# A fused transformer kernel: first integer FFN product on raw integers with a split input, last sample's FP4 tail in halves

### Which function is being tuned?

```python
def dequant(q, scales):                       # one group: the scale is one number per column
    return (q.astype(float32) - 128.0) * scales
h = layernorm(x) * ln_gamma + ln_beta
y = silu(h @ dequant(fc1_q, fc1_scales) + fc1_bias)      # fc1: 128 -> 512
z = y @ dequant(fc2_q, fc2_scales) + fc2_bias            # fc2: 512 -> 128
...
def fp4_quant_dequant(x):                     # blocks of 16 along the last dimension
    scale = maximum(max(abs(x_block)) / 6, 1e-12)
    return nearest_of_grid(x_block / scale) * scale
h = silu(fp4(x) @ fp4(w_gate).T) * (fp4(x) @ fp4(w_up).T)   # 128 -> 352
out = x + layernorm(fp4(h) @ fp4(w_down).T)                 # 352 -> 128
```

### Which lines change?

The first integer product: the weights stay the integers `q - 128`, now kept as fp32r, and their scales move into the `scale` operand of the SiLU that reads the product. The input `hT` is split into `x1h` (a cast to fp32r on GpSimd, `split_h`) and `x1l` (`hT - x1h`, `rest_h`, for samples 5 and 7 on GpSimd and for the six others on VectorE), and each fp32 product becomes two fp32r products that add up in PSUM. The multiplication of the weights by their scales and its load leave.

The last sample's FP4 rounding, transposes, output product, sum of squares, inverse root, addition and store are each done in two halves of 256 tokens (`part(n)`: n = 7 and n = 8 are the halves of sample 7).

Layout: PSUM banks and the order of the lists are new from about the sixteenth attention step on, and steps that more than one engine can do are dealt out anew. On VectorE, behind the attention blocks: 21 sets of statistics in place of 18, two copies of `z` in place of five, no copy of `q` in place of two, four scalings `scale_h` in place of three, no `rescale_x` in place of one, and one and a half `rescale_h` in place of one.

```diff
+        def part(n):
+
+            return (n, 0, C) if n < NB - 1 else (NB - 1, (n - NB + 1) * 2, (n - NB + 1) * 2 + 2)
...
                 if k == 0:
-                    pool.wait_ge(s["ffn_in"], 64)
+                    pool.wait_ge(s["ffn_in"], 48)
                     ins = pool.tensor_scalar(w1f[:], q1_sb[:], -128.0, None, ALU.add)
                 elif k == 1:
-                    pool.wait_ge(s["w1f_step"], 1)
-                    ins = pool.tensor_tensor(w1f[:], w1f[:], s1_sb[:], ALU.mult)
...
+            def split_h(n):
+
+                pool.wait_ge(s["hT_ready"], n + 1)
+                if n < 2:
+                    pool.wait_ge(s["h_done"], (STEPS - 1 + n) * K)
+                else:
+                    pool.wait_ge(s["h1_done"], (n - 1) * K)
+                pool.tensor_copy(x1h[n % 2][:], hT[n % 2][:]).then_inc(s["hh_ready"], 1)
+
+            def rest_h(n, **by):
+                pool.wait_ge(s["hh_ready"], n + 1)
+                after(pool, by)
+                pool.tensor_tensor(x1l[n % 2][:], hT[n % 2][:], x1h[n % 2][:].bitcast(F32), ALU.subtract)\
+                    .then_inc(s["hl_ready"], 1)
...
-                act.activation(y[n % 2][:, k, :], bank[B_F[n][k]][:], ACT.Silu, bias=vec_sb[:, 2 + k:3 + k])\
+                act.activation(y[n % 2][:, k, :], bank[B_F[n][k]][:], ACT.Silu, bias=vec_sb[:, 2 + k:3 + k],
+                               scale=vec_sb[:, 8 + k:9 + k])\
                    .then_inc(s["silu_done"], 1)
...
             def fc1(n, k, **by):
                 if k == 0:
-                    pe.wait_ge(s["hT_ready"], n + 1)
+                    pe.wait_ge(s["hl_ready"], n + 1)
                     if n == 0:
-                        pe.wait_ge(s["w1f_step"], 2)
+                        pe.wait_ge(s["w1f_step"], 1)
                 freed(by)
-                pe.matmul(bank[B_F[n][k]][:], w1f[:, k * P:(k + 1) * P], hT[n % 2][:], start=True, stop=True)\
-                  .then_inc(s["h1_done"], 1)
+                w = w1f[:, k * P:(k + 1) * P]
+                pe.matmul(bank[B_F[n][k]][:], w, x1h[n % 2][:], start=True, stop=False)
+                pe.matmul(bank[B_F[n][k]][:], w, x1l[n % 2][:], start=False, stop=True).then_inc(s["h1_done"], 1)
...
+                m, a, b = part(n)
+                for c in range(a, b):
                     for i in range(3):
-                        last = pe.matmul(bank[B_O[n]][:, c * P:(c + 1) * P], hqT[n % 2][i][0:JW[i], c * P:(c + 1) * P],
+                        last = pe.matmul(bank[B_O[n]][:, c * P:(c + 1) * P], hqT[m % 2][i][0:JW[i], c * P:(c + 1) * P],
                                          wdT[0:JW[i], i, :], start=(i == 0), stop=(i == 2))
                 last.then_inc(s["o_done"], 1)
...
-            gated(6, 0); gated(6, 1); round_h(5); lift_h(5); gated(6, 2); gated(6, 3); peak_h(6); scales_h(6)
-            invert_h(6); divide_h(6); gated(7, 0); magic_h(6); round_h(6); gated(7, 1); lift_h(6); gated(7, 2)
-            gated(7, 3); peak_h(7); scales_h(7); invert_h(7); divide_h(7); magic_h(7); round_h(7); lift_h(7)
-            rescale_h(7, hq_done=7); add_o(2, res_whole=3); add_o(3, res_whole=4); add_o(4, res_whole=5)
-            add_o(5, res_whole=6); add_o(6, res_whole=7); add_o(7, res_whole=8)
...
+            round_h(6); lift_h(6); gated(7, 0); gated(7, 1); add_o(3, res_whole=3); peak_h(7); scales_h(7)
+            invert_h(7); divide_h(7); gated(7, 2); magic_h(7); round_h(7); lift_h(7); gated(7, 3); peak_h(8)
+            scales_h(8); invert_h(8); divide_h(8); magic_h(8); round_h(8); lift_h(8); rescale_h(8, hq_done=8)
+            add_o(4, res_whole=2); add_o(5, res_whole=6); add_o(6, res_whole=8); add_o(7, res_whole=7)
+            add_o(8, res_whole=7)
```

More of the change, by code:

```diff
@@ L39, with sandwich @@
 LAST = STEPS - NB
[L40 to L58, removed]
+B_A = (4, 6, 4, 5, 7, 5, 5, 3)
+B_H = (6, 4, 5, 7, 5, 7, 6, 6)
+B_F = ((0, 1, 5, 1), (0, 1, 2, 1), (2, 1, 7, 6), (7, 4, 1, 6), (1, 6, 5, 6), (5, 1, 4, 1), (3, 2, 7, 1), (2, 3, 7, 6))
+B_Z = (6, 6, 2, 7, 6, 5, 3, 6)
+B_Y = (6, 2, 2, 5, 6, 7, 2, 6)
+B_E = (7, 1, 5, 0, 6, 1, 0, 1)
+B_R = (7, 1, 2, 0, 6, 1, 2, 1)
+B_I = (1, 7, 5, 6, 5, 7, 0, 0)
+B_S = (7, 2, 0, 0, 6, 7, 3, 7)
+B_Q = (6, 4, 6, 7, 2, 7, 1, 4)
+B_G = ((6, 5, 4, 5), (4, 7, 0, 7), (6, 3, 0, 5), (1, 2, 0, 3), (5, 5, 1, 6), (7, 2, 7, 4), (1, 3, 6, 2), (4, 5, 7, 1))
+B_U = ((3, 1, 6, 3), (3, 2, 5, 4), (0, 5, 3, 2), (3, 5, 6, 1), (3, 2, 4, 2), (4, 6, 1, 2), (2, 4, 5, 1), (3, 1, 0, 3))
+B_T = ((4, 7, 4), (6, 1, 7), (4, 6, 5), (3, 2, 3), (3, 1, 1), (1, 5, 4), (2, 7, 2), (3, 1, 3), (1, 0, 1))
+B_O = (4, 7, 5, 2, 6, 4, 2, 3, 1)
+B_W = (2, 6, 5)
+B_V = 4
+def sandwich(nc, x, wa, wo, w1, w2, vb, wri, vecs, q1, q2, s2, wgu, wd, out):
     with ExitStack() as ctx:
@@ L212, in spread, with hidden, per_block @@
             return t[:, 0:blocks].unsqueeze(2).broadcast_to([P, blocks, QB])
+        def part(n):
+            return (n, 0, C) if n < NB - 1 else (NB - 1, (n - NB + 1) * 2, (n - NB + 1) * 2 + 2)
+        def hidden(t, n):
+            _, a, b = part(n)
+            return t[:, a * INNER:b * INNER]
+        def per_block(t, n):
+            _, a, b = part(n)
+            return t[:, a * HB:b * HB]
         def vec(n, col):
@@ L260, in _ @@
                 sp.dma_start(wos, wo[i]).then_inc(s["wo_in"], 16)
[L262 to L265, removed]
+            for n in range(NB + 1):
+                m, a, b = part(n)
+                sp.wait_ge(s["o_added"], n + 1)
+                sp.dma_start(out[m, a * P:b * P].rearrange("(c p) d -> p c d", p=P),
+                             tok(row(res, m))[:, a:b, :]).then_inc(s["out_sent"], 16)
+            sp.wait_ge(s["out_sent"], 16 * (NB + 1))
         @block.gpsimd
@@ L433, in inv_o @@
                 pool.wait_ge(s["sqo_done"], n + 1)
-                rsqrt(veo[:, n, :], rso[:, n, :], *mean_sq(n, acco, mvo, summed), EPS).then_inc(s["rso_ready"], 1)
+                m, a, b = part(n)
+                src, scale = mean_sq(m, acco, mvo, summed)
+                step(pool.tensor_scalar(veo[:, m, a:b], src[:, a:b], scale, EPS, ALU.mult, ALU.add))
+                pool.tensor_tensor(rso[:, m, a:b], veo[:, m, a:b], nhalf[:, 0:b - a], ALU.pow).then_inc(s["rso_ready"], 1)
+            def split_h(n):
[10 more added lines that the diff above has]
+                    .then_inc(s["hl_ready"], 1)
             def over(ap):
@@ L499, in _ @@
[L499 to L508, removed]
@@ L666, in _, with square @@
                 slot(t)
-            def square(n, src, acc, done):
-                for c in range(C):
+            def square(n, src, acc, done, a=0, b=C):
+                for c in range(a, b):
                     o = slice(c * P, (c + 1) * P)
@@ L822, in copy_h @@
             def copy_h(n, i, **by):
+                m, a, b = part(n)
+                o = slice(a * P, b * P)
                 act.wait_ge(s["t_turned"], n * 3 + i + 1)
-                need(act, "o_done", n - 1)
+                need(act, "o_done", m - 1)
                 if n < 2 and i == 0:
@@ L898, in _ @@
+            copy_h(5, 0); copy_h(5, 1); square_o(3); silu_g(7, 0); silu_g(7, 1); copy_h(5, 2); square_o(4)
+            silu_g(7, 2); copy_h(6, 0); copy_h(6, 1); copy_h(6, 2); square_o(5); silu_g(7, 3); copy_h(7, 0)
+            copy_h(7, 1); copy_h(7, 2); square_o(6); square_o(7); copy_h(8, 0); copy_h(8, 1); copy_h(8, 2)
+            square_o(8)
         @block.tensor
@@ L1132, in turn_hq @@
                 freed(by)
-                for c in range(C):
+                m, a, b = part(n)
+                for c in range(a, b):
                     last = pe.transpose(bank[B_T[n][i]][0:JW[i], c * P:(c + 1) * P],
-                                        hb[n % 2][:, c * INNER + i * P:c * INNER + i * P + JW[i]], ident[:])
+                                        hb[m % 2][:, c * INNER + i * P:c * INNER + i * P + JW[i]], ident[:])
                 last.then_inc(s["t_turned"], 1)
@@ new lines, in _ @@
+            down(26, 3); up(27, 2); out1(29); k(30); up(27, 3); k(31); up(28, 0); v(30); down(27, 0); up(28, 1)
+            out2(25); down(27, 1); turn_a(0, kv_done=31); in2(26); down(27, 2); v(31); down(27, 3); wo_(30)
+            turn_a(1, kv_done=32); wo_(31); up(28, 2); out2(26); down(28, 0); in1(30); up(28, 3); in2(27)
+            down(28, 1); up(29, 0); down(28, 2); in1(31); up(29, 1); down(28, 3); turn_a(2, a_added=1); out1(30)
+            up(29, 2); down(29, 0); out2(27); up(29, 3); down(29, 1); in2(28); down(29, 2); up(30, 0)
@@ new lines, in _ @@
+            turn_h(0, a_added=2); down(29, 3); up(30, 1); turn_a(3, x1_ready=31); out1(31); up(30, 2); down(30, 0)
+            up(30, 3); down(30, 1); out2(28); down(30, 2); up(31, 0); down(30, 3); up(31, 1); in2(29)
+            turn_h(1, a_added=3); up(31, 2); turn_a(4, x1_ready=32); down(31, 0); up(31, 3); fc1(0, 0, hg_done=127)
+            down(31, 1); fc1(0, 1, hg_done=128); down(31, 2); fc1(0, 2, a_added=4); down(31, 3); out2(29)
```

(91 more changed lines are left out.)

351 lines of the change are left out of this document (153 added, 198 removed).

### What does the profiler show before the change?

How to read it: one execution, slowest core, us unless ns; L and a number is a source line. 1 busy time by engine, 2 the same in 40 slices (tenths; PEclk the granted TensorE clock), 3 DMA queues, 4 the chain that set the end, 5 groups by cost and what they waited for, 6 DMA issues and landing times.

```text
span 630.8 us, 8557 instructions
## 1 busy us (share of the span) xinstructions
PE 573.4 (91%) x2315; PEld 349.4 (55%) x2315; DVE 526.5 (83%) x1657; ACT 519.0 (82%) x1046; POOL 384.5 (61%) x461
## 2 busy tenths in 40 slices
PE   4689999999999999999999999999999977667984
PEld 2246656655655655556655566656555545345674
DVE  7886878778678678889889777769999999999994
ACT  3879899899899899998899996679999999942342
POOL 6434654743753753988735758777786947542466
PEclk9889999999999999999999999999999997798996
DMA  9200000010000010000000000000000000000003
GB/s 266 74 1 2 1 20 1 1 30 1 0 22 0 2 30 1 0 6 1 2 0 1 1 2 1 1 0 2 2 0 2 1 2 0 17 2 17 1 1 100
DMA packets 13103, 9.63 MB, mean 15 GB/s; under 512 B 960, under 2 KB 11648, under 8 KB 13056
## 3 DMA queue, kind: packets, MB, share of 16 engines
q1 hardware_dynamic: 13056, 9.09, 5.0%
HBM read 6.99 MB, written 2.10 MB: 14 GB/s over the span
## 4 chain that ended last, share of the span: by engine, by line
PE 59%; DVE 23%; ACT 7%; POOL 6%; issue 4%; DMA 1%; POOLq 0%; SPq 0%; DVEq 0%; ACTq 0%
PE bank L966 14%; PE bank L903 8%; PE bank L921 4%; PE bank L955 4%; PE bank L957 4%; PE bank L956 4%; PE bank L938 4%; PE bank L1062 3%; PE bank L931 3%; PE bank L926 3%; PE bank L1071 3%; PE bank L1041 2%; DVE res L1246 2%; DVE qx L1563 2%; DVE rT L1630 1%
## 5 line engine op out<-in xcount | busy, mean ns | idle before, releaser
L955 PE MATMUL bank<-x1h,w1h 128*128 128x512 f32 x128 | 85.0, 664 | 2.5 <-DVE x1l L1395 1.6
L333 POOL TENSOR_SCALAR ve<-mv 128x4 f32<-128x4 f32 x32 | 18.1, 564 | 100.7 <-DVE mv L1382 100.4
L966 PE MATMUL bank<-rT,iT 128*128 128x512 f32 x128 | 65.4, 593 | 0.0
L966 PE MATMUL bank<-hS,iT 128*128 128x512 f32 x128 | 65.4, 593 | 0.0
L1125 PE MATMUL bank<-wguT,xT 128*128 128x352 f32 x128 | 50.0, 528 | 11.4 <-ACT xT L811 7.3
L1362 DVE BATCH_NORM_STATS2 st<-bank 128x6 f32<-128x128 f32 x128 | 28.4, 284 | 31.6 <-PE bank L903 31.6
L574 ACT ACTIVATE hS<-bank,vb_sb 128x512 f32<-128x512 f32 x64 | 43.8, 687 | 13.0 <-PE bank L957 12.7
L957 PE MATMUL bank<-x1h,w1l 128*128 128x512 f32 x128 | 50.6, 396 | 0.0
L956 PE MATMUL bank<-x1l,w1h 128*128 128x512 f32 x128 | 50.3, 393 | 0.0
L574 ACT ACTIVATE rT<-bank,vb_sb 128x512 f32<-128x512 f32 x64 | 44.0, 688 | 4.9 <-PE bank L957 4.8
L1125 PEld LDWEIGHTS bank<-wguT,xT 128*128 128x128 f32 x128 | 26.0, 219 | 27.4 <-ACT xT L811 8.8
(11 more groups left out here) (256 smaller groups left out, 1808.4 us busy)
## 6 DMA issues: line engine op xcount, KB each, us to landing
res<-in_x SPq DMA_DIRECT2D x8, 256.0 KB, 4.7
iT<-in_w SPq DMA_DIRECT2D x8, 256.0 KB, 2.8
out_x<-res SPq DMA_DIRECT2D x8, 256.0 KB, 2.3
iT<-in_wa SPq DMA_DIRECT2D x4, 193.5 KB, 3.1
q_sb<-in_q SPq DMA_DIRECT2D x2, 256.0 KB, 5.1
s_sb<-in_s SPq DMA_DIRECT2D x2, 256.0 KB, 5.6
iT<-in_wo SPq DMA_DIRECT2D x4, 64.0 KB, 1.9
wgu_sb<-in_wgu SPq DMA_DIRECT2D x2, 128.0 KB, 5.2
```

The source lines that it names most:

```text
L955: pe.matmul(bank[c % 2][:], hi, x1h[n % 2][:], start=True, stop=False)
L966: mm = pe.matmul(bank[2][:], w2s[n // NB % 2][:, c * P:(c + 1) * P], hq4[c][:], start=(c == 0), stop=(c == K - 1))
```

### How long did it take before?

| | before |
|---|---|
| median of 3 runs | 631.24 us (630.68 to 632.88) |
| the profiled execution | 632.63 us, span 630.8 us |
| TensorE busy | 573.4 us (91%) |
| VectorE busy | 526.5 us (83%) |
| ScalarE busy | 519.0 us (82%) |
| GpSimd busy | 384.5 us (61%) |
| chain that ended last | TensorE 59%, VectorE 23%, ScalarE 7%, GpSimd 6% |

### What did the forecast say?

The prediction took TensorE as the limit from about 390 to 445 us, then VectorE, then a serial chain over the last sample. 631.2 less 4.5 from the split and 4.5 at the end gave 622 us, range 614 to 629.

### What happened to the run time?

The edit hardly moved the run time (-0.43%).

| | before | after |
|---|---|---|
| median of 15 runs each, on one chip | 630.83 us (630.16 to 632.96) | 629.29 us (627.35 to 630.41) |
| ratio, 95% interval | 1 | 0.9957 (0.9946 to 0.9969) |
| the profiled execution | 632.63 us, span 630.8 us | 627.61 us, span 625.8 us |

The change makes the kernel 0.43% faster, which is 2.7 us of 631.

What follows compares the result with a forecast made beforehand.

Steps and rivals of the forecast that it cites:

- The price of the split on TensorE: In fc1, two fp32r products for one fp32 save 0.40 us on each of 32: 12.8 us of TensorE time.
- How much of it passes: Up to 445 us, VectorE wins only some 10 us of idle time, less 5 us of added work: 4.5 us gained.
- the term for the steps dealt out anew: On VectorE, redistributing steps among the engines adds about 1 us of work, an estimate.
- The gain at the end: In the last sample's serial chain, halving the steps gains 4.5 us net.
- doubled instructions: In the last sample's rounding, working in halves doubles instructions and returns about 0.5 us of the gain.
- the 1.5 us term: At the end, transposes, squares and additions in halves save perhaps 1.5 us more.
- The strongest way to a slower kernel: VectorE takes 5 us more, fc1's longer way opens 3 us of waits, halves return 3 us: about 636 us; slower 0.08.

Runs made afterwards that it cites:

- the gates interleaved: Kernel before with only the last sample in halves, its gate products interleaved with its first half's rounding, five GpSimd restores slightly earlier: 633.45 us, ratio 1.0034.
- the gates first: Kernel before with the last sample in halves, its four gate products ahead of its rounding, six GpSimd restores moved before 600 us: 631.19 us, ratio 0.9987.

### Why the gain was less than half of what was forecast

The change made the kernel 0.43% faster, 2.7 us of 631. The forecast was 9 us, to 622 us, with a range from 614 to 629 us; its direction was right and the time lies at the upper edge. **The main cause: the new order of the engines' lists, with its new bank table, costs 11.0 us without the split and the halves, and the forecast had priced it at 1 us.** With the split and the halves both undone, and all else of the change in place, the kernel took 642.78 us, 1.0175 times the kernel before (1.0147 to 1.0202, so 9 to 13 us). From there the halves gave back 1.29% (8.1 us) and the split 0.89% (5.6 us), which leaves -0.43%. Taken the other way round the split gave 0.80% and the halves 1.38%, so the two hardly depend on each other. The 11.0 us are the price of an order that was made for both parts and lacks them here: part of it is waits that opened because the parts were taken out. How much of it the changed kernel still pays no run shows.

VectorE's account up to the start of the last sample's final rescaling shows where each part acts. Stretch from the start, then busy us by engine (VectorE's is the third), of the kernel before, with the new order alone, with order and halves, with order and split, and after the whole change:

```profile
0.00:614.25 614.25, 565.91 (x2279) 342.79 (x2279) 518.38 (x1632) 515.22 (x1027) 373.40 (x449) 0.97 0.05 13
```

```profile
0.00:624.63 624.63, 568.07 (x2279) 343.96 (x2279) 523.15 (x1660) 522.11 (x1023) 375.22 (x451) 0.98 0.05 13
```

```profile
0.00:621.88 621.88, 569.42 (x2297) 346.04 (x2297) 520.30 (x1668) 524.26 (x1037) 376.68 (x454) 0.98 0.05 13
```

```profile
0.00:618.93 618.93, 556.55 (x2279) 343.08 (x2279) 525.51 (x1667) 520.86 (x1023) 385.38 (x460) 0.97 0.05 13
```

```profile
0.00:616.81 616.81, 562.44 (x2297) 348.08 (x2297) 525.81 (x1674) 523.18 (x1037) 383.02 (x463) 0.96 0.05 13
```

| kernel | VectorE busy | VectorE idle (stretch less busy) | from there to the end | span |
|---|---|---|---|---|
| before | 518.4 | 95.9 | 16.55 | 630.8 |
| new order alone | 523.15 | 101.5 | 16.8 | 641.4 |
| order and halves | 520.3 | 101.6 | 9.8 | 631.7 |
| order and split | 525.5 | 93.4 | 16.6 | 635.5 |
| whole change | 525.8 | 91.0 | 9.0 | 625.8 |

Point by point:

- **The price of the split on TensorE was right.** One plain fp32 product of 0.86 us became two of 0.23 us: 0.40 us saved on each of 32, 12.8 us. The busy time of TensorE over the whole kernel fell less, by 8.3 us; its granted clock from 380 to 500 us was 0.94 where it had been 1.00, and what that cost was not priced.
- **How much of it passes was right as a mechanism, but its number fits partly by luck.** The forecast let it pass only as far as VectorE idles while TensorE holds it back, some 10 us, less about 4 us of subtractions and 1 us for the new order. Adding the split to order and halves cut VectorE's idle time by 10.6 us (101.6 to 91.0) and added 5.5 us of work, six subtractions of 0.68 us among it. By the medians it gained 5.6 us. But the forecast had read its 10 us from the kernel before, and there most of it stayed: from 380 to 420 us VectorE idled 10.1 us before and 8.9 us after. TensorE held less of that idle time than assumed. Of VectorE's waits from 380 to 500 us in the kernel before, 5.7 us ended directly on TensorE and 8.1 us on GpSimd; after the change, 2.2 us and 9.6 us. The longest wait for GpSimd, before and after (total us, times, longest):

```profile
DVE res L1246 <- POOL rs_a L393: 2.5, 3, 1.8
```

```profile
DVE res L1287 <- POOL rs_a L405: 2.9, 2, 2.5
```

The view that VectorE alone sets the pace, so that TensorE's time is worth nothing, is ruled out: undoing the split took 5.5 us of work off VectorE and made the kernel 5.6 us slower.
- **The failed step is the term for the steps dealt out anew.** It was called an estimate of 1 us and rested on no row. The order alone raises VectorE's idle time by 5.6 us and its work by 4.8 us up to the last rescaling. Of that work, 1.6 us is a rescaling of an earlier sample, and 2.3 us are two earlier samples' last additions, moved ahead of the last rescaling; the kernel before does them behind it, where VectorE waits for the output product anyway. These additions up to the last rescaling, before and with the order alone (count, busy us, mean ns):

```profile
L1246 DVE SCALAR_TENSOR_TENSOR res<-bank,rs_o,res 128x128 f32<-128x128 f32 x8 | 2.2, 341 | 0.4 <-DVE q_sb L1577 0.4
```

```profile
L1284 DVE SCALAR_TENSOR_TENSOR res<-bank,rs_o,res 128x128 f32<-128x128 f32 x16 | 4.5, 340 | 0.0
```

The idle time that the split wins back is thus in good part idle time that the new order had opened: measured from the kernel before, VectorE idles only 4.9 us less and works 7.4 us more, and the last rescaling starts 2.6 us later instead of 4.5 us earlier. Of the order's cost, 7.0 us have arisen when sample 6's rounding starts (602.34 against 595.33 us), half of it idle time and half work. From 380 to 500 us VectorE idles 7.1 us more, where its waits for TensorE's banks grow from 5.7 to 12.5 us, but it has done 3.2 us more work before 380 us. A further 3.4 us arise by the start of sample 7's rounding: 2.4 us of waiting for that sample's last gate product, which stands behind three output products in TensorE's list, and 1.0 us of the additions moved ahead. With the halves only the second half needs that product, and VectorE doesn't wait for it. So these 2.4 us count both in the order's 11.0 us and in what the halves give back.
- **The gain at the end was underrated.** The forecast was 4.5 us: 3.5 from half the rescaling and half the output product, 1.5 from transposes, squares and additions, less 0.5 for doubled instructions. The halves gained 8.1 us by the medians, with the 2.4 us of that wait among them. In the profiled pair the end behind the start of the last rescaling fell from 16.55 to 9.0 us: 3.75 from the output product (5.34 to 1.59), 0.74 from the rescaling, 1.3 between them (transposes and copies, 3.23 to 1.94) and 1.8 behind the product (squares, root, additions and store, 6.35 to 4.56). So the 1.5 us term measured 3.1. Of the 3.75, about 1.3 is TensorE's clock and not the halves: with the low part of the split left out, the same half product ran at a granted clock of 0.50 and took 2.91 us. The doubled instructions cost about 1.2 us, not 0.5 (halves take 0.89 to 0.90 us where the whole took 1.63, and the small scale steps 0.64 a half where the whole took 0.93).
- **The strongest way to a slower kernel named the right danger for the old order.** The longer way to fc1 was to open new waits in the in-order lists. With the split alone put into the old order it did: the kernel took 641.24 us, 9.4 us more than before, and the matrix products waited 7.2 us for the subtractions. In the changed order no engine waits for them. That is what the new order buys. The halves put alone into the old order gave 633.45 us with the gates interleaved and 631.19 us with the gates first, against 631.91 and 632.5 us before on those chips. With the gates first the end behind the start of the last rescaling did fall, from 16.55 to 9.8 us, but that rescaling started 5.4 us later, in part because GpSimd work that had been moved there slowed VectorE's rounding. So the halves shorten the end in the old order too; there the loss ahead of it took that back.

So neither part paid in the old order as it was placed there, both pay in the new one, and the new one without them is worse than the old by more than either pays. What stays open: which of its moves cost the 11 us, and what the old order with both parts would take, which no run tried. Bank table, the placement of GpSimd's restores and weights, and the three lists were undone in no run one by one. Nor is it shown that the old order couldn't take the split in another placement than the one tried.

### What carries over to other kernels?

A change that comes with a new order of in-order lists is two changes: price the order by what it does to the bounding engine's idle time, and where no row gives that price, widen the range by the size of the idle time in the stretch, not by a token microsecond. To learn what an optimisation is worth, undo it inside the final order and also undo everything but the order; put alone into the old order, it measures the old order's obstacles instead, and an order without its optimisations also measures the waits that their absence opens. Halving the last tile's serial chain pays at every link, the small ones after the last product included.

### What did the runs show of the hardware?

**GpSimd's work beside it lengthens VectorE's.** The same rounding instruction of sample 6, on two SBUF inputs, took 1.63 us in the kernel before (chain, 601.22) and 2.34 us where restores of GpSimd had been moved beside it. The line of GpSimd's timeline there, with three restores:

```profile
599.25 5.08 POOL L469 TENSOR_TENSOR res<-res,nmu 128x512 f32<-128x512 f32 x3
```

Three restores ran there from 586.93 us too, and beside them another rounding instruction of VectorE's took 1.72 us where the kernel before took 0.89:

```profile
590.84 1.72 DVE L1605 TENSOR_SCALAR vT<-qx 128x1408 int32<-128x1408 int32 x1
```

```profile
589.48 0.89 DVE L1577 TENSOR_SCALAR vT<-qx 128x1408 int32<-128x1408 int32 x1
```

Both sides slow down: 5.08 us for three is 1.69 us each, where five in a row took 5.03 us in the kernel before. The Trainium skill, page "SBUF — State Buffer", section "Who interferes with whom", states that a VectorE instruction with two SBUF inputs contends with a GpSimd instruction that reads SBUF, because its second input comes through a read interface that the two share. The 1.63 and 2.34 us agree with that. Filling GpSimd's idle gaps beside a full VectorE was therefore not free.

**TensorE's clock in the last product differs between the profiled kernels.** Windows of just that product, before (24 matmuls) and after (12):

```profile
619.10:624.45 5.35, 5.32 (x24) 5.14 (x24) 4.39 (x17) 0.88 (x8) 5.09 (x6) 0.53 0.69 196
```

```profile
619.65:621.24 1.59, 1.58 (x12) 1.39 (x12) 1.59 (x7) 0.00 (x0) 0.85 (x2) 1.00 0.94 258
```

The granted clock is 0.53 in the first, close to the lower level of 1.2 GHz, and 1.00, the upper level of 2.4 GHz, in the second. An earlier output product of the same 24 matmuls took 2.68 us in the kernel before, at 1.00. The 12 took 1.59, 2.37 and 2.91 us in the three kernels with halves in the new order, so this alone moves the end by up to 1.3 us, and it can't be put down to one part of the change. Ahead of the product TensorE had been busy 6.45 of the 10.2 us from 605.7 before, and 5.57 of the 7.7 us from 610.0 after, both still at 1.00.
